# One of four row blocks loaded by quadrant transfers from another queue

### What does this kernel compute?

```python
def gnn(x, adj, weight, bias):
    a = adj.astype(x.dtype)
    deg = jnp.sum(a, axis=1, keepdims=True)
    n_x = jnp.concatenate([a @ x / deg, x], axis=1)
    return n_x @ weight + bias

x = x + gnn(layernorm(x), adj, gnn_weight, gnn_bias)
# the router takes the mean over all rows, so all rows use the same two of eight experts
xn = layernorm(x)
logits = mean(xn, axis=0) @ Wr + br
w, i = top_k(softmax(scaled(softmax(logits))), 2)
ffn = sum(softmax(w)[k] * (gelu(xn @ W1[i[k]] + b1[i[k]]) @ W2[i[k]] + b2[i[k]]) for k in (0, 1))
out = x + layernorm_affine(ffn + xn)
```

### What does the change do?

Block k = 3 of every group is no longer loaded by two gathers on GpSimd, but by four plain transfers on SyncE's queue, one for each column quarter: 32 partitions, 2 x 4 KB each, 256 KB, in the order 0, 2, 1, 3. SyncE waits until the block's two casts of group b - 2 are done. Those of groups 0 and 1 are issued right behind SyncE's two loads of x. The semaphore of block 3 thus counts 64 a group in place of 32.

```diff
+        adj_v = adj.rearrange("(k n c e) (q s) -> n k q c e s", k=Q, n=NB, c=L, e=2, q=Q)
...
 def _(sp):
             for q in range(2):
                 sp.dma_start(x_res[32 * q:32 * q + 32, :, :], x_q[q]).then_inc(x_in, 16)
+
+            def load_last_block(b, s):
+                if not isinstance(b, int) or b >= 2:
+                    sp.wait_ge(cast_done, 8 * b - 14 + 2 * (Q - 1))
+                for q in (0, 2, 1, 3):
+                    sp.dma_start(adj_raw[s][L * q:L * q + L, Q - 1, :, :], adj_v[b, Q - 1, q])\
+                      .then_inc(adj_in[s][Q - 1], 16)
+
+            for b in range(2):
+                load_last_block(b, b)
+            with sp.Fori(2, NB - 1, 2) as b0:
+                for s in range(2):
+                    load_last_block(b0 + s, s)
...
-                        act.wait_ge(adj_in[s][k], 16 * (g - s) + 32)
+                        if k < Q - 1:
+                            act.wait_ge(adj_in[s][k], 16 * (g - s) + 32)
+                        else:
+                            act.wait_ge(adj_in[s][k], 32 * (g - s) + 64)
...
             for b in range(2):
-                for k in range(Q):
+                for k in range(Q - 1):
                     load_adj(b, k)
...
             def step(g, s):
-                for k in range(Q):
+                for k in range(Q - 1):
                     if g + 2 < NB:
                         pool.wait_ge(cast_done, 8 * g + 2 * k + 2)
                         load_adj(g + 2, k)
```

### Where does the old version spend its time?

One profiled execution on the slowest core, in us unless ns is written; L12 is line 12 of the kernel. 1 busy time (PEld: TensorE's weight loads), 2 busy tenths in 40 slices (PEclk: granted clock), 3 DMA queues, 4 the chain that ended last, 5 costly groups with the idle time before them and its releaser, 6 DMA issues.

```text
span 326.3 us, 5920 instructions
## 1 busy us (share of the span) xinstructions
PE 216.8 (66%) x1955; PEld 190.9 (59%) x1955; DVE 186.4 (57%) x516; ACT 210.2 (64%) x364; POOL 220.1 (67%) x301
## 2 busy tenths in 40 slices
PE   0000000489878687597867777975999679999990
PEld 0000000377756576486756666865999559999980
DVE  0460898455547266285383473663647763676774
ACT  1000309999997988969899869899494245443410
POOL 8778889777778888878878788787313313544442
PEclk9999999999989999978999979799699879999996
DMA  8999000999999999999999999999650000111111
GB/s 199 333 409 387 2 1 0 316 391 393 389 368 344 336 301 352 328 320 355 319 326 345 315 325 352 300 352 335 212 164 2 2 1 0 40 43 43 40 48 51
DMA packets 28788, 74.53 MB, mean 228 GB/s; under 512 B 2432, under 2 KB 11664, under 8 KB 28768
## 3 DMA queue, kind: packets, MB, share of 16 engines
q0 software_dynamic: 18672, 67.46, 57.4%
q1 hardware_dynamic: 8016, 5.77, 6.2%
q10 hardware_dynamic: 2080, 1.05, 1.5%
HBM read 72.17 MB, written 2.10 MB: 228 GB/s over the span
## 4 chain that ended last, share of the span: by engine, by line
PE 31%; POOL 30%; issue 15%; ACT 14%; DVE 7%; DVEq 1%; ACTq 0%; POOLq 0%
POOL adj_raw L355 19%; ACT adj_pair L245 13%; PE bank L746 12%; PE bank L892 8%; PE bank L879 3%; PE bank L880 2%; PE bank L881 2%; POOL rstd L386 2%; POOL deg_spread L407 2%; DVE xs L492 2%; POOL x_res L416 2%; PE bank L770 1%; POOL rstd L397 1%; PE bank L774 1%; DVE adj_t L509 1%
## 5 line engine op out<-in xcount | busy, mean ns | idle before, releaser
L245 ACT ACTIVATE adj_pair<-adj_raw 128x1024 f16<-128x1024 int32 x128 | 165.2, 1340 | 0.9 <-issue 0.9
L355 POOL DMA_INDIRECT adj_raw<-in_adj_dram,load_idx x128 | 122.6, 958 | 36.0 <-issue 33.5
L746 PE MATMUL bank<-adj_t,xs_parts 128*128 128x256 f16 (+2 forms) x1280 | 127.6, 264 | 23.2 <-DVE adj_t L509 22.9
L746 PEld LDWEIGHTS bank<-adj_t,xs_parts 128*128 128x128 f16 x1280 | 108.2, 103 | 39.5 <-DVE adj_t L509 21.6
L509 DVE STREAM_TRANSPOSE adj_t<-adj_pair 128x1024 uint32<-128x1024 uint32 (+1 forms) x65 | 77.8, 1211 | 23.0 <-ACT adj_pair L245 22.5
L328 ACT ACTIVATE adj_t<-bank,b_sel 128x512 f32<-128x512 f32 x32 | 21.4, 688 | 26.3 <-PE bank L881 26.3
L521 DVE SCALAR_TENSOR_TENSOR x_stage<-bank,x_res 128x256 f32<-128x256 f32 x14 | 5.9, 418 | 56.8 <-POOL x_res L416 56.8
L241 ACT ACTIVATE xs_parts<-xs 128x1024 f16<-128x1024 f32 x4 | 4.2, 1057 | 42.4 <-DVE xs L492 42.4
L892 PEld LDWEIGHTS bank<-adj_pair,adj_t 128*128 128x128 f32 x256 | 30.6, 192 | 1.0
L892 PE MATMUL bank<-adj_pair,adj_t 128*128 128x128 f32 x256 | 30.7, 275 | 0.0
L770 PE MATMUL bank<-wg,xs_t 128*128 128x128 f32 x64 | 11.5, 306 | 23.1 <-DVE rdeg L524 23.1
(11 more groups left out here) (110 smaller groups left out, 311.8 us busy)
## 6 DMA issues: line engine op xcount, KB each, us to landing
adj_raw<-in_adj_dram,load_idx POOLq DMA_INDIRECT x128, 5.7
out_dram<-adj_raw SPq DMA_DIRECT2D x32, 64.0 KB
x_res<-in_x_dram ACTq DMA_DIRECT2D x2, 512.0 KB, 8.2
x_res<-in_x_dram SPq DMA_DIRECT2D x2, 512.0 KB, 9.2
adj_raw<-in_L_ffn_W_dram SPq DMA_DIRECT2D x1, 1024.0 KB, 5.4
adj_raw<-in_L_ffn_b_dram SPq DMA_DIRECT2D x1, 512.0 KB, 9.9
wg<-in_L_gnn_weight_dram POOLq DMA_DIRECT2D x1, 128.0 KB, 8.0
bg_all<-in_L_gnn_bias_dram POOLq DMA_DIRECT2D x1, 64.0 KB, 7.4
```

The costliest lines, as they stand in the source:

```text
L245: act.activation(adj_pair[:, k, :, e], adj_raw[s][:, k, e, :], ACT.Copy, accum_out=deg_part[s][:, k, e:e + 1]).then_inc(cast_done, 1)
L355: pool.indirect_dma_start(out=adj_raw[b % 2][:, k, e, :], out_offset=None, in_=adj_rows, in_offset=bass.IndirectOffsetOnAxis(ap=load_idx[: ...
L746: mm = pe.matmul(p_agg[s][:, 2 * L * k0:2 * L * k1].rearrange("p (k r) -> p k r", k=k1 - k0), xs_parts[:, b, part, :], adj_t[s][:, k0:k1, ...
```

### How long did it take before?

| | |
|---|---|
| runs | 325.4 us median (324.9, 325.4, 328.48) |
| profiled execution | 328.15 us, its span 326.3 us |
| granted TensorE clock | 0.943 on average |
| PE / ACT / DVE / POOL busy | 216.8 / 210.2 / 186.4 / 220.1 us |
| DMA | 74.53 MB, mean 228 GB/s |
| GpSimd gathers | 128, 122.6 us busy, 36.0 us idle just before them |
| casts of adj (ScalarE) | 128 of 1340 ns, and 128 read-outs of the sum of 182 ns |

### What happened to the run time?

Change in run time: +1.5%.

| | before | after |
|---|---|---|
| runs, median | 325.98 us (324.9 to 328.48, 4 runs) | 330.47 us (329.08 to 331.67, 4 runs) |
| profiled execution, its span | 328.15 us, 326.3 us | 329.08 us, 327.3 us |
| granted TensorE clock | 0.943 | 0.923 |
| PE / ACT / DVE / POOL busy | 216.8 / 210.2 / 186.4 / 220.1 us | 215.4 / 210.9 / 188.8 / 190.3 us |
| GpSimd gathers, us from issue to landing | 128, 5.7 | 96, 18.6 |

The ratio of after to before is 1.0149, 95% interval [1.0097, 1.0201]: slower by about 1.5%, where 312.5 us was forecast. Ratios in this document compare fast runs alone (those within 1.5% of the fastest of their kernel), while medians are over all runs listed, so a ratio can differ a little from the quotient of two medians.

The account below looks back on a forecast made before the run. GpSimd was taken to bound the front and the loop, with ScalarE the next limit at 11.6 us a group and DMA keeping up: 325.4 - 5 (front) - 10 (loop) + 2 (TensorE) = 312.4 us; predicted 312.5, range 304 to 323.

Parts of the forecast that it names:

- the one that let DMA keep up: Loop: DMA at 393 GB/s needs 10.7 us for a group's 4.19 MB, so it should keep up, though closely.
- GpSimd's turn: Loop: eight gathers and about 2.7 us of small work set the 12.7 us period; six gathers make it 10.2 us.
- way to the other side: Loop: 32-partition transfers at 210 GB/s make a group 13.0 to 13.5 us, kernel about 332 us; slower by over 1%: 0.13.
- The front: Kernel start: four gathers fewer before the first inverse deviation move everything behind them up by 4 x 1.25 = 5 us.
- ScalarE's 11.4 us a group: Loop: ScalarE is the next limit, 20 records a group at 35 in 20 us; 11.6 us with small gaps.
- the loop's term: Loop: gain of 1.1 us a group in the nine or so groups where GpSimd leads the chain, 10 us.
- a lower clock in a faster loop: Loop: TensorE, busy 18.1 of 20 us at clock 0.85, has less slack in a shorter period; takes back 2 us.

### Why was the prediction wrong?

The forecast was 312.5 us, and the kernel took 330.47 in place of 325.98, ratio 1.0149 [1.0097, 1.0201].

**The main cause.** A transfer that reaches only partitions of one half of the memory (0 to 63, or 64 to 127) takes the DMA engines about one and a half times as long for the same bytes as one that reaches both, and it lengthens the gathers that share the engines. With a quarter of adj coming so, a group of rows took 13.2 us of full DMA (share 1.03, 318 GB/s; before, 12.2 us at 343 GB/s and a share of 0.96), and the loop, which GpSimd had paced at up to 12.7 us a group, became bound by DMA. The same 4 KB pieces on the same queue took 328.74 us in four transfers of 32 partitions, 331.32 us in two of 64 (0 to 63, 64 to 127), 311.98 us in three of which the middle one covered partitions 32 to 95, and 305.06 us in one transfer of 128. Only the cut differs among these four.

Where the time goes, from 60 to 220 us (queue: packets, MB, share of 16 engines; q0 has the gathers, q1 SyncE's queue), first after the change, then with block 3 in one transfer of 128 partitions:

```profile
q0 software_dynamic: 10407, 37.90, 71.8%
q1 hardware_dynamic: 3908, 12.85, 30.8%
```

```profile
q0 software_dynamic: 11556, 42.05, 69.7%
q1 hardware_dynamic: 5042, 16.06, 26.0%
```

A share of 16 engines' 160 us, divided by the bytes, is the engine time of a 4 KB piece: 251 ns in the transfers of 32 partitions against 170 ns in that of 128, and 199 against 174 ns for the gathers beside them (183 ns before, with gathers alone). The same working gives 257 ns for two transfers of 64 partitions, and 209 ns, about the middle of 251 and 170, where half of the block went in the window 32 to 95. A group has 256 pieces of the first kind and 768 of the second, so against the run with one transfer the slow transfers' own excess is 1.3 us a group and the lengthening of the gathers 1.2 us. As an estimate that charges all of the loss to the slow kind: the other three quarters, 3.15 MB at the 406 GB/s that gathers and 128-partition transfers reached together, take 7.7 us of the 13.2; 5.5 us are left for 1.05 MB, which is 191 GB/s.

The Trainium skill, page "SBUF — State Buffer", section "Door 1: The DMA port swizzle", states that partitions 0 to 31 and 0 to 63 reach the same 8 of 16 ports and that bit 6 of the partition number picks the half. The runs agree: 64 partitions in 0 to 63 and 64 to 127 were as slow as 32 (331.32 against 328.74 us), and shifting the window to 32 to 95 gained 19.3 us. The same page, section "Can I just issue two DMAs to hit both halves?", says that two transfers at once, one in each half, hardly gain over one (+6%). The runs fit that too, though none has one transfer alone or another order beside it: the change's order 0, 2, 1, 3 alternates the halves, and ran at 318 GB/s.

**The step that failed.** The step is the one that let DMA keep up. The prediction took 393 GB/s, seen while gathers of 128 partitions ran alone, and let the new quadrant transfers move at it: 10.7 us a group, "so it should keep up". The term was 13.2 us, above the 12.7 us of GpSimd's turn, so the gain of 1.1 us a group, 10 us in all, became a loss. The warning stood in the profile: in the first 10 us, where the quadrant loads of x ran, the DMA share was 0.94 at 210 GB/s. The prediction read it, made it its way to the other side (13.0 to 13.5 us a group, about 332 us), and still gave slower 0.13. Those loads come in pieces of 512 B, so by that row alone the cause was ambiguous; that was a reason for an even chance, not for a small one. It is also why the nearness of this way's price is in part luck: no run shows that the 210 GB/s of the small pieces and the 191 GB/s above have one cause.

**The front.** Predicted 5 us, because GpSimd issues four gathers less (4 x 1.25 us). GpSimd was free 5 us earlier (its first inverse deviation began at 25.5 in place of 30.3 us), but x was late. SyncE's quadrant transfers are issued from 1.8 us on, while x is still being loaded, and 170 packets of ScalarE's loads of x came only between 15 and 24 us, where before all had come by 13 us. VectorE's first statistics began at 23.2 us in place of 12.9, they took until about 31, and the normalisation started at 31.5 in place of 32.8 us; the first cast came at 47.1 in place of 49.7 us. With the front alone changed it came at 48.5 us, and the kernel took 323.09 us against 325.41 (ratio 0.9922 [0.9871, 0.9972]): 2.3 us, not 5. This term was mis-sized, since the wait that ended last changed from GpSimd to x.

**GpSimd's turn.** That part was right: with eight gathers and small work a group took 12.7 us, ten times in a row from 98 to 226 us, and six gathers left GpSimd 30 us less to do. After the change GpSimd waited 41.7 us for casts before its gathers, and 2.2 us before it. It bought nothing, since ScalarE in turn waited 20.6 us for gathers, which landed after 18.6 us in place of 5.7. With the loop alone changed and the front as before the kernel took 332.94 us, 7.5 above before (ratio 1.0242 [1.0159, 1.0324]).

**The size of the gain, had DMA kept up.** With the block in one 128-partition transfer, the casts ran from 45.2 to 225.7 us, 11.3 us a group; before they ran from 49.7 to 247.8, 12.4 a group. That is 17.6 us in the loop and 4.5 in front of it, 22 in all, where the prediction had 10 + 5 - 2. ScalarE's 11.4 us a group was read well; the loop's term was too small because it took 11.6 us for it and counted nine groups, where GpSimd had set 12.7 us in ten. Ten groups at 12.7 in place of 11.3 us make 14 us; the other 3 us are not broken down. This kernel loads other rows into block 3 than the reference's; four 32-partition transfers of the very same rows took 328.74 us, so that alone is about 2 us of gain.

**TensorE.** The granted clock fell a little, 0.943 to 0.923 on average (0.966 in the run that took 305.06 us). It was lower where TensorE was busy less: 0.88 from 60 to 220 us with 120 us busy, 0.95 before with 126, and 0.96 with 136 in the run of one transfer. The prediction took 2 us off for a lower clock in a faster loop; the fastest loop here had the higher clock, so the runs show no such loss. What the clock was worth no run separates.

### What carries over to other kernels?

Before moving a load from one queue to another, ask how each transfer lies in the partitions, not only who issues it: one transfer over all 128 partitions and four over 32 each moved at 406 and at 281 GB/s beside the same gathers, from 60 to 80 us, and made a kernel of 305.06 and of 328.74 us. A DMA share near 1 says that the engines are occupied and not that they are at their rate: read the GB/s beside it. And freeing an issuer pays only as far as the next limit holds under the new kind of load, so price the next limit with rows in which that kind of load runs.

### What did the runs show that was not expected?

- A shift by 32 partitions is worth four times what the whole change lost: partitions 32 to 95 in one transfer, with 0 to 31 and 96 to 127 beside it, gave 311.98 us, and 0 to 63 with 64 to 127 gave 331.32.
- Half-span transfers lengthen the gathers beside them: a 4 KB piece of the gathers took 199 ns of engine time beside transfers of 32 partitions and 174 ns beside those of 128, and that is nearly half of what DMA lost between these two.
- DMA can lose far more than the kernel does. After the change the last gather landed about 14 us later than before, and the last cast ended 2 us later, since the two buffers had held a reserve.
- DMA read adj at 406 to 409 GB/s for 40 us with the two queues together (60 to 100 us of the run with one transfer).
- A load can be held up by another queue. With SyncE's transfers of adj issued right behind its loads of x, it was ScalarE's loads of x that ended late: 170 of their 2080 packets between 15 and 24 us with 32-partition transfers, and 155 with 128-partition ones, although DMA then ran at 385 GB/s from 12 to 24 us. Before, all were through by 13 us. Why these few packets come last was not tried.
